# Post-norm attention and low-rank FFN on 8 cores: the FFN of a row group moved behind the scores of the next group, first casts moved to GpSimd

### Which function is being tuned?

```python
# x (4, 8192, 1024) f32; Wq, Wk, Wv, Wo (1024, 1024); U1 (1024, 256), V1 (256, 4096), U2 (4096, 256), V2 (256, 1024)
scores = (x @ Wq) @ (x @ Wk).T, causal, * 1024 ** -0.5
attn = softmax(scores) @ (x @ Wv) @ Wo
x = layernorm(x + attn)
ffn = gelu((x @ U1) @ V1 + b1, tanh form) @ U2 @ V2 + b2
x = layernorm(x + ffn)
```

### What was edited?

The FFN of groups 0 to 5 moves behind all scores of the next group and ahead of its transposes; its last product `f` goes between the value sums. The FFN of group 6 goes behind the projection of group 7. All eight z tiles of the next group stand ahead of the transposes of the normed rows. The narrow product's two tiles stand around the last score chunk; the copies out of `xt`, `p1` and `q2` are shared by ScalarE and VectorE, and `x1t` and `h_sb` share the storage of `ot`. GpSimd casts the 16 pieces of Wv and Wo and the 8 of x for group 1. The product `m` takes its rows for all eight banks at once, `w` is computed whole ahead of group 0's transposes, and group 1's chunks stay in SBUF. The second layer norm's pieces go between the copies of the sums; the last group's rows are normed one after the other as their `f` tiles end.

```diff
+LAST = NG - 1
+LAG = 5
...
+def ffn_before(g):
+    return 0 < g < LAST
...
+CAST.update({p: ("cast_pool", i + 1) for i, p in enumerate(VO + Y)})
...
-            cast_done(g, VO[11])
+            for p in VO:
+                cast(p)
             cast_done(g, VO[15])
...
-                if (g, ti) == (1, 3):
-                    t.wait_ge(d_c1, 16)
-                    return P, c1
-                if g > 1 or ti > 1:
+                if g > 1:
                     return ring, loaded(("s", g, ti))
+                if g == 1 and ti > 1:
+                    return ring, (ti - 2) * 4096
...
+            def ffn(g, turning):
...
+                for rc in range(2):
+                    emptied(("p1", g, rc))
+                    for fc in range(4):
+                        if rc == 0:
+                            claim(("h", g, fc))
+                        hidden_part(g, fc, rc)
...
+                for fc in range(4, 32):
+                    claim(("h", g, fc))
                     for rc in range(2):
+                        hidden_part(g, fc, rc)
+                    if fc >= LAG:
+                        down(g, fc - LAG)
+                for i in range(LAG):
+                    if turning and i < 4:
+                        turn_tile(g + 1, 0, i)
+                    down(g, 32 - LAG + i)
...
+            def sums(g):
+                nt = chunks(g)
+                for c, j in turn_order(g)[4 if ffn_before(g) else 0:8]:
+                    turn_tile(g, c, j)
+                for c in range(nt - 2):
+                    turned(g, c)
+                    for e in range(2):
+                        values_chunk(g, e, c)
+                    for j in range(4):
+                        turn_tile(g, c + 2, j)
+                    if ffn_before(g) and c < 4:
+                        final(g - 1, c)
...
+            product_by_rows("m", wqt, wkt, 0, (("q", 0), ("q", 1), ("k", 0)))
+            product_by_rows("m", wqt, wkt, 1, (("k", 1),))
...
+            for p in VO:
+                cast_done(t, p)
+            product_by_tiles("w", wvt, wo_sb, 0)
+            product_by_tiles("w", wvt, wo_sb, 1)
+
+            for g in range(NG):
+                sums(g)
                 if g == 0:
+                    turned_x(1, 0)
+                    turned_x(1, 1)
...
+                project(g)
+                if g < LAST:
...
+                    for f in range(8):
+                        z_tile(g + 1, f)
+                    turn_normed(g)
+                    for ti in range(chunks(g + 1) - 1):
+                        score_tiles(g + 1, ti)
+                    if ffn_before(g + 1):
+                        narrow(g, 0)
+                        score_tiles(g + 1, chunks(g + 1) - 1)
+                        narrow(g, 1)
+                        ffn(g, True)
+                    else:
+                        score_tiles(g + 1, chunks(g + 1) - 1)
+                        narrow(g, 0)
+                        narrow(g, 1)
+                else:
+                    ffn(g - 1, False)
+                    turn_normed(g)
+                    final(g - 1, 0)
+                    final(g - 1, 1)
+                    narrow(g, 0)
+                    narrow(g, 1)
+                    final(g - 1, 2)
+                    final(g - 1, 3)
+                    ffn(g, False)
+                    for j in range(4):
+                        final(g, j)
...
+                    if ffn_before(g + 1):
+                        narrow_out(g, 1)
+                        for c, j in turn_order(g + 1):
+                            rescale(g + 1, c, j)
+                        denominators(g + 1)
...
+                    for j in range(4):
+                        final_out(g, j)
+                        ln2_statistics(g, j)
+                        if j > 0:
+                            ln2_out(g, j - 1)
+                    ln2_out(g, 3)
```

More of the change, by code:

```diff
@@ L55, in product, with z @@
                 name + ("_act" if e % 2 == 0 else "_dve"))
-    def z(g, f):
-        put(ring, ring_out, ("z", g, f), "z")
+    def z(g, fs):
+        for f in fs:
+            put(ring, ring_out, ("z", g, f), "z")
     def scores(g, ts):
@@ L67, in turned_x, with turn, hidden, final @@
             for h in range(2):
-                put(ring, ring_out, ("xp", g, c, j, h), "xp_act" if h == 0 else "xp_dve")
+                put(ring, ring_out, ("xp", g, c, j, h), xp_by(j, h))
+    def turn(g, c, j):
+        put(ring, ring_out, ("t", g, c, j), "turn_dve" if j % 2 == 0 else "turn_act")
+    def hidden(g):
+        for rc in range(2):
+            put(acc, acc_out, ("q2", g, rc), "q2_act" if rc == 0 else "q2_dve")
+        for fc in range(32):
+            put(ring, ring_out, ("h", g, fc), "gelu")
+    def final(g, js):
+        for j in js:
+            for h in range(2):
+                put(ring, ring_out, ("f", g, j, h), "r2")
+    def narrow(g, rc):
+        put(ring, ring_out, ("p1", g, rc), "p1_dve" if g < LAST - 1 else "p1_act")
     product("m", 0, RB)
@@ L72, in psum_numbers @@
     turned_x(0, 0)
-    for f in range(6):
-        z(0, f)
+    z(0, range(4))
     turned_x(0, 1)
-    for f in range(6, 8):
-        z(0, f)
+    z(0, range(4, 8))
     scores(0, range(2))
     product("w", 0, 8)
+    product("w", 1, 8)
     for g in range(NG):
[L81 to L84, removed]
+        nt = chunks(g)
+        order = turn_order(g)
+        for c, j in order[4 if ffn_before(g) else 0:8]:
+            turn(g, c, j)
         for e in range(8):
             put(acc, acc_out, ("av", g, e), "ot_act" if e % 2 == 0 else "ot_dve")
+        for c in range(nt - 2):
+            for j in range(4):
+                turn(g, c + 2, j)
+            if ffn_before(g) and c < 4:
+                final(g - 1, [c])
+        if g == 1:
+            final(0, [2, 3])
         if g == 0:
-            product("w", 1, 8)
             turned_x(1, 0)
+            turned_x(1, 1)
         for j in range(4):
@@ L92, in psum_numbers @@
                 put(ring, ring_out, ("wo", g, j, h), "x1")
[L93 to L97, removed]
+        if g < LAST:
+            z(g + 1, range(8))
+        else:
+            hidden(g - 1)
         for j in range(4):
             for h in range(2):
[L100 to L115, removed]
+                put(ring, ring_out, ("xt", g, j, h), "xt_act" if h == 0 else "xt_dve")
+        if g < LAST:
+            scores(g + 1, range(chunks(g + 1) - 1))
+            if ffn_before(g + 1):
+                narrow(g, 0)
+            scores(g + 1, [chunks(g + 1) - 1])
+            if not ffn_before(g + 1):
+                narrow(g, 0)
+            narrow(g, 1)
+            if ffn_before(g + 1):
+                hidden(g)
+                for j in range(4):
+                    turn(g + 1, 0, j)
+        else:
+            final(g - 1, [0, 1])
+            narrow(g, 0)
+            narrow(g, 1)
+            final(g - 1, [2, 3])
+            hidden(g)
+            final(g, range(4))
     return ring, ring_out, acc, acc_out
@@ L156, in load_count @@
 def load_count(n):
-    return n // SLOTS + (1 if n % SLOTS == 0 else 0)
-QK = [(a, 2 * i, 0) for i in range(4) for a in "qk"]
-QK += [("q", 2 * i, 1) for i in range(4)] + [("k", 2 * i, 1) for i in range(4)]
+    return n // SLOTS
+QK = []
+for _i in range(4):
+    QK += [("q", 2 * _i, 0), ("k", 2 * _i, 0), ("q", 2 * _i, 1)]
+QK += [("k", 2 * _i, 1) for _i in range(4)]
+X0 = [("x", b, None) for b in range(8)]
 VO = []
@@ L368, in _ @@
             g.dma_start(out=b2_sb[:, :], in_=b2_d.ap()[:, :]).then_inc(d_v2, 16)
-            cast_done(g, Y[2])
-            cast_done(g, Y[3])
+            for p in Y:
+                cast(p)
+            cast_done(g, Y[7])
             for rc in range(2):
@@ L447, in _ @@
[L447 to L453, removed]
+            for p in X0:
+                load_piece(p)
+            for i, p in enumerate(VO):
+                if i < 8:
+                    cast_done(s, QK[i])
+                if i >= 14:
+                    cast_done(s, VO[i - 14])
+                load_piece(p)
@@ L455, in _ @@
+            for b in range(8):
+                cast_done(s, VO[b + 2] if b < 6 else VO[b + 8])
+                load_piece(Y[b])
             for c in range(2):
                 store_turned(c, ring[:, c * 4096:(c + 1) * 4096])
[L457 to L463, removed]
@@ L476, in _ @@
+            for c in range(4):
+                s.wait_ge(d_ct[c], 16)
+            s.wait_ge(s_full, RING[("s", 1, 1, 3)] + 1)
             load_xo(1)
             for g in range(2, NG):
-                nt = 2 * g + 2
-                for t in range(nt):
+                for t in range(chunks(g)):
                     load_scores(g, t)
-                    if g == NG - 1 and t == 3:
+                    if g == 3 and t == 0:
+                        s.wait_ge(out_of["m_act"], 8)
+                        s.wait_ge(out_of["m_dve"], 8)
+                        s.dma_start(out=mscr.ap()[:, :], in_=m_sb).then_inc(d_ms, 16)
```

(182 more changed lines are left out.)

640 lines of the change are left out of this document (275 added, 365 removed).

### Where does the old version spend its time?

How to read it: one execution, slowest core, us unless ns; L and a number is a source line. 1 busy time by engine, 2 the same in 40 slices (tenths; PEclk the granted TensorE clock), 3 DMA queues, 4 the chain that set the end, 5 groups by cost and what they waited for, 6 DMA issues and landing times.

```text
span 1695.2 us, 26259 instructions; the slowest of 8 cores (1687.4 to 1695.2 us)
## 1 busy us (share of the span) xinstructions
PE 1575.7 (93%) x8505; PEld 780.7 (46%) x8672; DVE 674.8 (40%) x1394; ACT 623.6 (37%) x1255; POOL 97.5 (6%) x137
## 2 busy tenths in 40 slices
PE   7888949999999999999999999999999999999985
PEld 2444424445444544454444454444454454454432
DVE  2435244172536251650525521453520535361053
ACT  3532621742355126440264420554420264441033
POOL 0111011010100010100101000110000001000000
PEclk9999979999999999999999999999999999999988
DMA  9899973845646546516755246645246215424301
GB/s 291 261 246 154 123 182 100 100 150 177 121 100 199 171 103 95 197 46 196 177 88 199 101 148 225 78 130 182 96 144 217 99 45 204 150 100 150 124 1 50
DMA packets 72046, 242.47 MB, mean 143 GB/s; under 512 B 4960, under 2 KB 10224, under 8 KB 61296
## 3 DMA queue, kind: packets, MB, share of 16 engines
q1 hardware_dynamic: 60320, 190.86, 33.5%
q0 software_dynamic: 11600, 49.93, 19.9%
HBM read 252.40 MB, written 52.43 MB: 180 GB/s over the span
## 4 chain that ended last, share of the span: by engine, by line
PE 88%; DMA 4%; issue 2%; ACT 2%; DVE 2%; DVEq 1%; SPq 0%; another core or an unknown queue 0%; ACTq 0%
PE ps L620 27%; PE ps L588 26%; PE ps L746 7%; PE ps L738 6%; PE ps L693 6%; PE ps L572 6%; PE ps L604 3%; DMA p_sb<-xtb 2%; PE ps L724 2%; PE ps L772 1%; PE ps L562 1%; DMA wf<-xo 1%; ACT p_sb L879 1%; PE ps L550 1%; DMA wf<-wkt 1%
## 5 line engine op out<-in xcount | busy, mean ns | idle before, releaser
L620 PE MATMUL ps<-p_sb,x_ring 128*128 128x512 bf16 (+3 forms) x2243 | 465.8, 362 | 12.6 <-ACT p_sb L859 4.0
L588 PE MATMUL ps<-x_ring,zt 128*128 128x512 bf16 (+2 forms) x2166 | 445.7, 362 | 2.3 <-ACT zt L782 0.4
L620 PEld LDWEIGHTS ps<-p_sb,x_ring 128*128 128x128 bf16 x2304 | 217.9, 98 | 236.6 <-issue 14.5
L588 PEld LDWEIGHTS ps<-x_ring,zt 128*128 128x128 bf16 x2208 | 211.4, 98 | 228.2 <-issue 0.5
L792 ACT ACTIVATE p_sb<-ps,nm 128x512 bf16<-128x512 f32 (+3 forms) x288 | 187.3, 651 | 283.8 <-DVE nm L917 283.7
L917 DVE TENSOR_REDUCE nm<-ps 128x1 f32<-128x512 f32 (+3 forms) x288 | 184.5, 645 | 214.1 <-PE ps L588 213.1
L894 ACT ACTIVATE p_sb<-ps,b_sb 128x512 bf16<-128x512 f32 x256 | 171.6, 688 | 37.4 <-PE ps L738 36.4
L1033 DVE CAST ot<-ps 128x512 bf16<-128x512 f32 x32 | 22.1, 692 | 344.0 <-PE ps L620 344.0
L746 PE MATMUL ps<-p_sb,wf 128*128 128x512 bf16 x501 | 146.3, 379 | 10.1 <-ACT p_sb L894 9.5
L738 PE MATMUL ps<-p_sb,wf 128*128 128x512 bf16 x502 | 146.3, 379 | 1.2 <-ACT p_sb L782 0.6
L385 POOL TENSOR_TENSOR rstd<-vpe,mhalf 128x1 f32<-128x1 f32 x64 | 47.6, 744 | 1461.6 <-DVE vpe L951 1461.6
(11 more groups left out here) (74 smaller groups left out, 980.0 us busy)
## 6 DMA issues: line engine op xcount, KB each, us to landing
x_ring<-xtb SPq DMA_DIRECT2D x67, 1024.0 KB, 5.7
x_ring<-xnb SPq DMA_DIRECT2D x48, 1024.0 KB, 5.4
x<-xo SPq DMA_DIRECT2D x32, 512.0 KB, 9.1
xnb<-xn POOLq DMA_DIRECT2D x8, 2048.0 KB, 37.8
out<-x POOLq DMA_DIRECT2D x28, 512.0 KB, 7.1
xtb<-xt POOLq DMA_DIRECT2D x12, 1024.0 KB, 22.7
x_ring<-xnb SPq DMA_DIRECT2D x16, 768.0 KB, 4.6
wf<-wvt SPq DMA_DIRECT2D x8, 512.0 KB, 17.7
```

The lines of the kernel that those rows point to most:

```text
L588: mm = t.matmul(ps[b][:, 0:w], zt[:, ec * 512 + j * 128:ec * 512 + (j + 1) * 128], xs[:, off + ec * 512:off + ec * 512 + w], start=(ec == ...
L620: mm = t.matmul(ps[b][:, q0:512], ring[:, off + k * step:off + k * step + 128], P[:, p0 + q0:p0 + 512], start=(c == 0 and k == 0), stop=(c ...
```

### How long did it take before?

| what | before |
|---|---|
| time, median of 3 runs | 1699.0 us (1697.43 to 1701.47) |
| span of the profiled execution, slowest core | 1695.2 us |
| spans of the 8 cores | 1687.4 to 1695.2 us |
| TensorE matmul busy | 1575.7 us (93%) |
| VectorE, ScalarE, GpSimd busy | 674.8, 623.6, 97.5 us |
| chain that ended last, by engine | PE 88%, DMA 4%, ACT 2%, DVE 2%, issue 2% |
| DMA, mean | 143 GB/s |

### Faster or slower?

The edit saved 3.9% of the run time.

The changed kernel takes 1632.2 us (1630.82 to 1633.33) beside 1698.2 us before in the same runs: a ratio of 0.9607, 95% interval 0.9593 to 0.962. The profiled span falls from 1695.2 to 1630.6 us, TensorE's idle time from 119.5 to 70.1 us (span less busy), and its busy time by 15.2 us, since the granted clock stays up.

The account below looks back on a forecast made before the run. TensorE was taken to bound the kernel, busy 1575.7 of 1695.2 us, with its idle time and lower-clock stretches to be won. Terms 21 + 23 + 4 + 8 - 2 = 54 us gave 1645 us, range 1622 to 1675.

Parts of the forecast that it names:

- groups 2 to 6: Middle groups: rescaling under the FFN, narrow product over last exponentials, eight z tiles over first layer norm; 4 to 5 us each, 23 us.
- the end: Group 7 and the tail: group 6's FFN fills last layer norm's holes, final rows normed and stored singly; 8 us gained.
- the start: Start, product Wv Wo waiting for sixteen cast pieces: 2 us of loss counted.
- Group 1's chunk: Fourth key chunk stays on the chip: its 18.3 us reload wait and some 3 us of slow matmuls go; 21 us.
- 3 us of slow matmuls: Group 1, behind the reload wait, in a stretch granted 0.72 of the clock: some 3 us go, within the 21 us.
- the other waits of that stage: Group 1, waits besides the reloaded chunk: about 4 us gained.
- The first GELU's wait: TensorE's wait for the first GELU, 9.5 us over all groups, listed among the middle groups' idle time.
- the norming and storing of the last rows one by one: Tail: final rows normed and stored singly, part of the 8 us from group 7 and the tail.
- The doubt: Start: GpSimd's unknown cast speed; 3 us a piece loses some 14 us, 5.5 us gives about 1703 us; slower kernel 0.09.
- the other case: Start, if GpSimd keeps up with the loads: a gain of a few us by fewer waits.

### Why was the prediction right, and where its reasons were not?

**The outcome.** Forecast were 1645 us (1622 to 1675) and a kernel that is faster; 1632.2 us were measured, 66 us less than before. The main cause is the one that was named: TensorE bounds the kernel, and it waits less. Of its 119.5 us of idle time 49.4 are gone, and its matmuls take 15.2 us less because the clock stays up. Three runs that changed one part each price its largest pieces: the new place of the FFN of groups 0 to 5 is worth 16.4 us and that of group 6 8.0 us, where matmuls that were there anyway fill the holes, and the wait for one reloaded key chunk, which is gone, some 14.5 us. The other 27 us are spread over the smaller moves. By medians of the eight cores 25.4 us came from the stage of group 1, 21.4 from groups 2 to 6, 12.6 from the end and 6.5 from the start; on the slowest core it is 28.4, 22.9, 12.8 and 0.5. Forecast were 25, 23, 8 and -2. So the sum fell short by 12 us in two terms, the end and the start, and two others came out right, of which one by luck.

**Group 1's chunk.** The forecast took 21 us for a read-back from DRAM that is dropped, an 18.3 us wait and 3 us of slow matmuls behind it, and 4 us for the other waits of that stage. The sum was right, its parts were not. In the kernel before, with nothing but this wait taken away, the time fell by some 14.5 us and the stage by 15.4 (127.2 to 111.9 us by medians of the cores). The 3 us were there: 6.0 us behind the wait ran at half the clock. But 18.3 us is the wait of the slowest core; over the eight cores it was 12.2 to 19.8 us, median 16.6. The other 10.0 us of the stage, not 4, came from the rest of the change: 3.1 from the place of the FFN, and 6.9 that no run takes apart. That the two errors cancel is luck.

The reason for the wait was not asked for, and it is not the obvious one. Read back 52 us earlier into a free place, in the kernel before, the chunk landed only 4 us sooner: 16.1 us of wait were left and the time stayed (1694.9 us). With GpSimd's DRAM-to-DRAM casts of x issued behind it as well, it landed in 7 us and the time fell. So the wait was for a full DMA system, and the change wins because this transfer no longer exists, not because it starts sooner. The Trainium skill, in "DMA: Bandwidth & Descriptors", section "Queues, rings and completion order", says that an engine takes turns between its queues, packet by packet. The trace of the run with the early read-back agrees: in 50 us 157 packets of the casts and 159 of the other queue passed. But the turns were equal in number and not in time: a packet of a cast, 32 KB, held its engine for 4.7 us on average, one of the other queue, 2 to 8 KB, for 0.4 us, so the casts had 92.2% of the engines' time and the other queue 7.6%.

**Groups 2 to 6.** The sum was right (23 us forecast, 21.4 to 22.9 measured), its reason only in part. It put everything on the order of TensorE's work: rescaling under the FFN, the narrow product over the last exponentials, eight z tiles over the layer norm. With these three undone, the casts of x issued early again as before, and all else of the change kept, the kernel took 1648.6 us, 16.4 us more, and these five stages were 11.0 us longer by medians of the cores. That is about half of what they gained. The rest, some 2 us of group 5's 4.1, stayed with the shared copies, the deeper lead of the hidden tiles and the pieces of the layer norm between the sums; no run separates these. The first GELU's wait, which the forecast listed among the idle time to be won, went only from 9.5 to 6.0 us.

**The end.** The forecast gave 8 us to group 7 and the tail; 12.8 us were measured. The step that was mis-sized is what a filled hole is worth: idle time fell by 8.9 us, and 4.0 us more came from matmuls at a higher clock, which the sum left out. Moving only the FFN of group 6 back ahead of group 7's sums cost 8 us: TensorE again waits 3.4 us at once for the normed rows, and runs behind it at a lower granted clock (0.85 of full speed in the last 78.3 us, against 0.90). The step that brought nothing is the norming and storing of the last rows one by one. From the first matmul of the last product to the end of the span it took 21.5 us before and 21.9 us after, as these lines of TensorE's timeline before and after show (start, us):

```profile
1673.73 0.38 PE L772 MATMUL ps<-v_sb,q_sb 128*128 128x512 bf16 x1 [0.73 <-DVE q_sb L1064]
```

```profile
1608.70 3.72 PE L808 MATMUL ps<-v_sb,q_sb 128*128 128x512 bf16 x16 [0.62 <-ACT q_sb L902]
```

VectorE does the same operations there in either order, in 15.4 us before and 16.1 us after.

**The start.** The doubt was GpSimd: at 5.5 us for each cast the kernel would have been slower, about 1703 us by the forecast. (Its own numbers give about 1699: 1643 us without the loss of 2, and 55.5 us from 76.5 to 132 us.) A cast took 1.04 us, as the first and the last of the sixteen show (start, us, idle before):

```profile
50.98 1.04 POOL L411 CAST p_sb<-wf 128x1024 bf16<-128x1024 f32 x1 [47.91 <-DMA wf<-wvt]
...
77.12 1.04 POOL L411 CAST p_sb<-wf 128x1024 bf16<-128x1024 f32 x1 [0.22 <-DMA wf<-wo]
```

They end at 78.2 us, before TensorE comes to them at 83.5 us. The forecast counted a loss of 2 us for the start, with a gain of a few us as the other case; it gained 6.5 us by medians of the cores (145.9 to 139.4) and 0.5 on the slowest core. That term had the wrong sign: GpSimd's casts, priced as a possible loss, are worth 3.6 us on the median core. With the casts given back to ScalarE and VectorE the start took 143.0 us by medians; the time, 1634.1 us, is not clear of the noise. Another term the forecast did not price: the product Wq Wk^T, in its new order by eight banks, ends at 51.9 us instead of 43.8. With the old order of that product put back into the changed kernel it took 1625.7 us, 6.5 us less, and the start 136.4 us by medians, 3.0 us less. What wins the rest is behind that product: on the slowest core the stretch from the end of group 0's scores to the first z tile of group 1 fell from 72.9 to 62.0 us. No run takes it apart.

### What carries over to other kernels?

Cut both traces where the same work is done and compare stage by stage, on all cores: a forecast that is right in its sum can be right for half its reasons, and the slowest core of one profile can hide in its start what the others gained (0.5 against 6.5 us). A wait for a transfer says nothing of why it is late; look at who fills the DMA engines in that stretch, and with how large packets, before you start it sooner, and look there again when you move bulk casts, since their new place may be harmless only because of the work that was moved in front of it. Work that fills a hole can be worth more than the hole where the clock fell behind it.

### What did the runs show of the hardware?

DRAM-to-DRAM casts from float32 to bf16 went in packets of 32 KB, counted by the bf16 bytes written (896 packets for the 28 MB that all such casts of the kernel before write), and each held a DMA engine for 4.7 us on average. They kept the 16 engines at 92.2% of their time while they wrote 103 GB/s, from twice as many bytes of float32; the float32 loads of the first 44 us ran at 293 GB/s at a share of 0.96. Packets of 2 to 8 KB from another queue passed one for one with them, 159 beside 157 in 50 us. So a read-back of 1 MB, behind a store of 1 MB, landed 72.4 and 86.8 us after its issue, and 6.7 and 7.0 us with the casts out of the way. GpSimd casts 128x1024 from float32 to bf16 in 1.04 us, VectorE in 0.69 us. After the 18.3 us wait TensorE was granted half its clock for 6.0 us; over the whole stage, which has a second such piece, the same matmuls took 105.4 instead of 99.6 us.
